# Windowed attention: numerators and denominators in the same rows, division by VectorE, projection one unit behind, three token buffers

## What was changed

The denominators are no longer made by ones in `vx`. A constant operand `dsel` of ones is multiplied with the exponentials in 16 products of 128 columns, so that denominators come in the same rows as the numerators, in columns beside them. Two images are now put into one set of 128 rows: images 2 and 3 take the 16 rows of every 32 that held the denominators, so numerators and denominators have 128 columns each. VectorE inverts the denominators and multiplies, both out of PSUM. ScalarE's copy, the shift product and GpSimd's multiplication are gone. `project` runs one unit behind instead of two; tokens are staged in three buffers instead of two, and a unit's staging stands ahead of the key spread on GpSimd.

```diff
             def sums(u, b):
...
-                for i in range(IMGS):
-                    for e in range(2):
-                        for g in range(4):
-                            h = 2 * g + e
-                            mm = nc.tensor.matmul(po(u)[32 * g:32 * g + 32, WTOK * i:WTOK * i + WTOK], vx[:, b, i, h, :],
-                                                  ex[:, b, i, WTOK * h:WTOK * h + WTOK], start=(e == 0), stop=(e == 1))
+                for i in range(2):
+                    for s in range(2):
+                        for e in range(2):
+                            for g in range(4):
+                                at = 16 - 16 * s + 32 * (NH * (2 * s + i) + 2 * g + e)
+                                nc.tensor.matmul(pnm[32 * g:32 * g + 32, i], vx[:, b, at:at + 32],
+                                                 ex[:, b, 2 * s + i, WTOK * (2 * g + e):WTOK * (2 * g + e + 1)],
+                                                 start=(s == 0 and e == 0), stop=(s == 1 and e == 1))
+                for s in range(2):
+                    for e in range(2):
+                        for g in range(4):
+                            mm = nc.tensor.matmul(pdn[32 * g:32 * g + 32], dsel[:, e, 16 - 16 * s:48 - 16 * s],
+                                                  ex[:, b, 2 * s:2 * s + 2, WTOK * (2 * g + e):WTOK * (2 * g + e + 1)],
+                                                  start=(s == 0 and e == 0), stop=(s == 1 and e == 1))
                 mm.then_inc(a_pv, 1)
...
             for u in range(u0, end):        # TensorE
...
+                    max_scores(u + 1, 1 - b, 3)
+                    values(u + 1, 1 - b, min(u + 3, end))
                 if u > u0:
-                    denominators(u - 1, 1 - b)
-                if u + 1 < end:
-                    values(u + 1, 1 - b, min(u + 3, end))
-                    max_scores(u + 1, 1 - b, 3)
+                    project(u - 1, 1 - b)
                 sums(u, b)
-                if u - 2 >= u0:
-                    project(u - 2, b, min(u + 2, end))
...
-            denominators(end - 1, 1)
+            project(end - 1, 1)
             expand(pe, blk, 0)
-            pe.wait_ge(a_res, end - 2)
-            project(end - 2, 0, end)
             keep_clock(5, 5)
             contract(pe, blk, 0)
             keep_clock(5, 6)
-            project(end - 1, 1, end)
...
-            def sums_copy(u, b):            # ScalarE
-                act.wait_ge(a_pv, u + 1)
-                after(act, a_ots, u - 1)
-                nc.scalar.activation(nd[:, b].rearrange("p i n -> p (i n)"), po(u), ACT.Copy).then_inc(a_nd, 1)
...
+            def divide(u, b):               # VectorE
+                dve.wait_ge(a_pv, u + 1)
+                if u > u0:
+                    dve.wait_ge(a_pr, u)
+                nc.vector.reciprocal(rden[:, b], pdn).then_inc(a_rden, 1)
+                dve.wait_ge(a_rden, u + 1)
+                after(dve, a_pr, u - 1)
+                nc.vector.tensor_tensor(ots[:, b], pnm, rden[:, b], ALU.mult).then_inc(a_ots, 1)
...
-                if u - 3 >= u0:
-                    residual(u - 3)
+                if u - 1 >= u0:
+                    divide(u - 1, 1 - b)
+                if u - 2 >= u0:
+                    residual(u - 2)
...
-                if u - 2 >= u0:
-                    reciprocals(u - 2, b)
                 if u + 1 < end:
                     spread(u + 1, 1 - b)
...
+            for i in range(n):              # GpSimd
+                if i + 3 < n:
+                    stage(u0 + i + 3, (i + 3) // 2, 2 * (u0 + i + 2))
+                if i + 2 < n:
+                    spread(u0 + i + 2, i % 2, u0 + min(i + 4, n))
+                between(i)
```

More of the change, by code:

```diff
@@ L56, in shape_constants @@
     x = p % 32
-    cols["jsel"] = ((x < 16)[:, None] & (x[:, None] % 8 // HD == np.arange(2)[None])).astype(f)
+    cols["jsel"] = (x[:, None] // 16 * 2 + x[:, None] % 8 // HD == np.arange(4)[None]).astype(f)
     sel = np.zeros((P, P), f)
     for r in range(P):
-        if x[r] < 16:
-            sel[8 * (r // 32) + 4 * (x[r] // 8) + r % HD, r] = 1
+        sel[8 * (r // 32) + 4 * (x[r] % 16 // 8) + r % HD, r] = 1
+    dsel = np.zeros((P, 2, 48), f)
+    for e in range(2):
+        for w in range(2):
+            at = 16 + 8 * e + HD * w
+            dsel[WTOK * w:WTOK * w + WTOK, e, at:at + HD] = 1
+    cols["dsel"] = dsel.reshape(P, 96)
     cols["sel"] = sel
@@ L71, in shape_constants @@
     cols["ident"] = np.eye(P, dtype=f)
-    cols["shift"] = (p[:, None] == (p - x + 16 + x % 16)[None]).astype(f)
     tok = np.arange(WTOK)
@@ L190, in build @@
         wv = sb("wv", [P, 2, QUAD, C])
-        wp = sb("wp", [P, 2, 2, C])
+        wp = sb("wp", [P, 2, 2, 2, C])
         w1 = sb("w1", [P, 2, 2, QUAD, C])
@@ L239, in build @@
         ind = sb("ind", [P, 4, P], F32R)
-        vx = sb("vx", [P, 2, 4, NH, 32])
+        vx = sb("vx", [P, 2, 16 + 4 * NH * 32])
+        dsel = const("dsel").rearrange("p (e c) -> p e c", e=2)
         hn = sb("hn", [P, TOK])
-        hs = sb("hs", [P, 2, P])
+        hs = sb("hs", [P, 3, P])
         q32 = sb("q32", [P, 2, 2, WTOK])
@@ L251, in build @@
         e3 = ex[:].rearrange("p b t n -> p (b t) n")
-        nd = sb("nd", [P, 2, 4, WTOK])
-        rden = sb("rden", [P, 2, 4, WTOK])
-        ots = sb("ots", [P, 2, 4, WTOK])
+        rden = sb("rden", [P, 2, 2, WTOK])
+        ots = sb("ots", [P, 2, 2, WTOK])
         s_const = sem("s_const")
@@ L272, in build @@
         (a_hs, a_qk, a_v, a_q32, a_k32, a_qm, a_kb, a_qx, a_vx, a_mx, a_red, a_mt, a_mxx, a_s, a_exp,
-         a_pv, a_nd, a_den, a_rden, a_ots, a_pr, a_res, a_kbd) = [sem("a_" + n) for n in (
-             "hs qk v q32 k32 qm kb qx vx mx red mt mxx s exp pv nd den rden ots pr res kbd".split())]
+         a_pv, a_rden, a_ots, a_pr, a_res, a_kbd) = [sem("a_" + n) for n in (
+             "hs qk v q32 k32 qm kb qx vx mx red mt mxx s exp pv rden ots pr res kbd".split())]
         (n_hi, n_lo, n_mx, n_red, n_m8, n_mt, n_cr, n_g, n_gv, n_s, n_exp, n_pv, n_y, n_z, n_nd, n_rcp, n_tmp,
@@ L449, in last_of_block @@
             return u % UNITS0 == UNITS0 - 1
[L451 to L455, removed]
+        pnm = ps[:, 6, 0:P].rearrange("p (i n) -> p i n", i=2)
+        pdn = ps[:, 6, P:2 * P].rearrange("p (i n) -> p i n", i=2)
         def ppr(u):
-            bank, at = (6, 0) if last_of_block(u) else (0, 3 * P)
-            return ps[:, bank, at:at + P].rearrange("p (w n) -> p w n", w=2)
+            bank = 7 if last_of_block(u) else 6
+            return ps[:, bank, 2 * P:3 * P].rearrange("p (w n) -> p w n", w=2)
         def masked_kind(u):
@@ L487, in values @@
                 after(pe, a_vx, u)
-                nc.tensor.matmul(ps[:, 0, P:2 * P], hs[:, b, :], wv[:, blk].rearrange("p i c -> p (i c)"),
+                nc.tensor.matmul(ps[:, 0, P:2 * P], hs[:, u % 3, :], wv[:, blk].rearrange("p i c -> p (i c)"),
                                  start=True, stop=True).then_inc(a_v, 1)
@@ L493, in queries_keys @@
                 after(pe, a_k32, u)
[L494 to L497, removed]
+                after(pe, a_vx, u - 1 if u > u0 + 1 else u)
+                nc.tensor.matmul(ps[:, 0, 0:P], wq[:, blk].rearrange("p i c -> p (i c)"), hs[:, u % 3, :], start=True, stop=True)
+                nc.tensor.matmul(ps[:, 0, 2 * P:3 * P], wk[:, blk].rearrange("p i c -> p (i c)"), hs[:, u % 3, :],
                                  start=True, stop=True).then_inc(a_qk, 1)
@@ L537, in sums @@
                 pe.wait_ge(a_vx, u + 1)
-                after(pe, a_nd, u)
-                after(pe, a_rden, u - 1)
-                for i in range(IMGS):
+                after(pe, a_ots, u)
+                after(pe, a_res, u - 1)
+                for i in range(2):
[6 more added lines that the diff above has]
+                                                 start=(s == 0 and e == 0), stop=(s == 1 and e == 1))
@@ L546, in sums, with project @@
                 mm.then_inc(a_pv, 1)
-            def denominators(u, b):
-                pe.wait_ge(a_nd, u + 1)
+            def project(u, b):
+                pe.wait_ge(a_ots, u + 1)
                 if not last_of_block(u):
[L551 to L559, removed]
-                for w in range(2):
-                    for i in range(IMGS):
-                        mm = nc.tensor.matmul(ppr(u)[C * i:C * i + C, w, :], wp[:, blk, w, :], ots[:, b, i, :],
-                                              start=True, stop=True)
+                    after(pe, a_res, u)
+                for w in range(2):
+                    for s in range(2):
+                        for i in range(2):
+                            r = slice(C * (2 * s + i), C * (2 * s + i) + C)
+                            mm = nc.tensor.matmul(ppr(u)[r, w, :], wp[:, blk, s, w, :], ots[:, b, i, :],
+                                                  start=True, stop=True)
@@ L666, in values @@
                         op = nc.scalar.activation(
```

(46 more changed lines are left out.)

## The computation

```python
def _block(x, ...):                      # two blocks, the second with shifted windows and a mask
    h = layernorm(x, n1g, n1b)           # windows of 8x8 tokens, 32 channels, 8 heads of 4
    q, k, v = qkv(h)
    attn = softmax(einsum('bhnd,bhmd->bhnm', q * SCALE, k) + bias + mask)
    o = einsum('bhnm,bhmd->bhnd', attn, v) @ pw + pb
    x = x + o
    return x + gelu(layernorm(x, n2g, n2b) @ f1w + f1b) @ f2w + f2b
# then a dense attention over all 1,024 tokens of each image, with a residual
```

## Where the time went without the edit

| What | Value |
|---|---|
| time, median of 3 runs | 289.86 us (289.74 to 291.25) |
| profiled execution, its own time | 289.58 us |
| profiled execution, its span | 287.8 us |
| PE busy | 246.1 us (86%) |
| VectorE busy | 203.6 us (71%) |
| ScalarE busy | 170.7 us (59%) |
| GpSimd busy | 122.1 us (42%) |

### One profiled run, no edit

How to read it: one execution, slowest core, us unless ns; L and a number is a source line. 1 busy time by engine, 2 the same in 40 slices (tenths; PEclk the granted TensorE clock), 3 DMA queues, 4 the chain that set the end, 5 groups by cost and what they waited for, 6 DMA issues and landing times. The chain is left out here.

```text
span 287.8 us, 7176 instructions; the slowest of 8 cores (285.1 to 287.8 us)
## 1 busy us (share of the span) xinstructions
PE 246.1 (86%) x2782; PEld 156.1 (54%) x2782; DVE 203.6 (71%) x317; ACT 170.7 (59%) x404; POOL 122.1 (42%) x148
## 2 busy tenths in 40 slices
PE   0995699988988799956989999989798999999991
PEld 0564566555655467425666666555657654645330
DVE  1276889899997633764889998954459987878313
ACT  1395546656764647744775765584432577777880
POOL 3091869999852121421888989430000001101111
PEclk9998699999999999978999999999999999999998
DMA  6800000000004100000000320000115540000100
GB/s 160 261 6 0 2 0 6 0 2 2 2 2 117 34 0 2 0 0 0 2 3 3 75 68 11 2 3 0 36 41 116 120 110 5 20 19 20 24 14 18
DMA packets 6897, 9.43 MB, mean 33 GB/s; under 512 B 1840, under 2 KB 3920, under 8 KB 6864
## 3 DMA queue, kind: packets, MB, share of 16 engines
q1 hardware_dynamic: 6416, 8.20, 11.8%
q10 hardware_dynamic: 448, 0.79, 1.0%
HBM read 3.06 MB, written 0.52 MB: 12 GB/s over the span
## 5 line engine op out<-in xcount | busy, mean ns | idle before, releaser
L827 POOL TENSOR_TENSOR kbx<-k,cst 64x1024 fp32r<-64x1024 f32 x30 | 62.6, 2089 | 18.3 <-ACT k L643 15.1
L657 ACT ACTIVATE ex<-ps 128x512 f32<-128x512 f32 x64 | 35.0, 601 | 24.5 <-PE ps L532 23.1
L734 DVE TENSOR_REDUCE mneg<-ps 128x8 f32<-128x512 f32 x64 | 42.4, 685 | 8.1 <-PE ps L511 7.1
L1149 DVE TENSOR_REDUCE m<-ps 128x1 f32<-128x512 f32 x64 | 41.0, 678 | 9.8 <-PE ps L1040 9.3
L1040 PE MATMUL ps<-rop,lop 127*128 127x512 f32 (+1 forms) x128 | 42.2, 437 | 1.5 <-DVE rop L1047 0.5
L1224 ACT ACTIVATE ex<-ps 128x512 f32<-128x512 f32 x64 | 35.4, 602 | 9.8 <-PE ps L1040 9.8
L1238 POOL TENSOR_TENSOR tmp<-nd,rcp 128x128 f32<-128x128 f32 x7 | 3.2, 457 | 80.5 <-DVE rcp L1165 80.5
L753 DVE RECIPROCAL rden<-ps 128x256 f32<-128x256 f32 x16 | 28.0, 1750 | 7.4 <-PE ps L552 6.3
L359 PE MATMUL ps<-cst 128*128 128x128 f32 x168 | 25.6, 293 | 7.2 <-DMA cst<-shape_constants 7.2
L1040 PEld LDWEIGHTS ps<-rop,lop 127*128 127x128 f32 (+1 forms) x128 | 21.8, 189 | 17.2 <-DVE m L1149 7.8
L511 PE MATMUL ps<-kbx,qm 128*128 128x512 f32 x64 | 26.0, 446 | 5.1 <-DVE mneg L734 5.0
(11 more groups left out here) (123 smaller groups left out, 406.6 us busy)
## 6 DMA issues: line engine op xcount, KB each, us to landing
kbx<-bmq SPq DMA_DIRECT2D x4, 256.0 KB, 4.3
kbx<-bmq SPq DMA_DIRECT2D x8, 128.0 KB, 3.2
lop<-hi SPq DMA_DIRECT2D x6, 128.0 KB, 2.3
rop<-hi SPq DMA_DIRECT2D x6, 128.0 KB, 2.4
cst<-shape_constants SPq DMA_DIRECT2D x1, 752.0 KB, 12.0
xa<-x_dram ACTq DMA_DIRECT2D x2, 256.0 KB, 7.6
byk<-biases_dram SPq DMA_DIRECT2D x4, 128.0 KB, 9.6
xq<-xb SPq DMA_DIRECT2D x32, 16.0 KB, 1.8
```

The lines of the kernel that those rows point to most:

```text
L657: nc.scalar.activation(ex[:, b, i, :], ps[:, EXP_BANKS[i], :], ACT.Exp).then_inc(a_exp, 1)
L734: nc.vector.tensor_reduce(mneg[:, b, NH * t:NH * t + NH], ps[:, 2 + at % 2, :].rearrange("p (h m) -> p h m", h=NH), AX_X, ALU.max, negate= ...
L827: nc.gpsimd.tensor_tensor(pairs(kbx, b, a)[r], k32[r, b].unsqueeze(2).broadcast_to([64, 2, NH, WTOK]), head8[r].unsqueeze(1).unsqueeze(3). ...
L1149: nc.vector.tensor_reduce(m16[:, i % 2, nb, half:half + 1], ps[:, m % 3, :], AX_X, ALU.max).then_inc(n_red, 1)
```

## On the chip

Change in run time: +2.3%.

The changed kernel took 296.46 us (median of 4 runs, 296.09 to 297.33) beside 290.08 us of the kernel before: ratio 1.0229, 95% interval 1.0198 to 1.0259. The profiled execution took 297.33 us, its span 295.5 us on core 4. First the page's busy times and its line on the transfers that carry instructions.

The account below looks back on a forecast made before the run. VectorE was taken to bound both attention blocks, the limit then passing to TensorE. 4 us from the first block, 1.5 us from the second and about 0.5 us at each block's end made 6.5 us: 283.5 us, between 279.5 and 288.

Parts of the forecast that it names:

- the step of the prediction that lost the most: TensorE in each unit: loses the shift product, about 0.4 us, and gains 16 products of 128 columns, estimated at 0.85 us.
- The limit passes to TensorE, at about 7.1 us: Attention units: TensorE's work rises by 0.4 to 0.5 us, to about 7.1 us without mask, 8 us masked, and bounds.
- the first block's gain: First attention block: a unit falls from 7.8 to about 7.1 us, six times, 4 us.
- The second block falls by about 0.25 us a unit: Second attention block, with five masked units of 8 us: about 0.25 us less a unit, 1.5 us.
- About 0.5 us at each end of a block: Ends of the blocks: the last projection leaves the place between the MLP and the next norm, about 0.5 us each.
- VectorE's part: VectorE in each unit: inversion of 1750 ns becomes about 933 ns plus a multiplication of 250 ns, about 0.57 us less.
- The rival that was named: Division waits for its round's sums, TensorE and VectorE alternate, added products cost 16 times 0.45 us: about 293 us; slower, 0.06.

Follow-up runs that it names:

- the one with 6588: The kernel before with 16 more products of 128 columns in each unit, put ahead of the sums, their results overwritten: 300.27 us, ratio 1.037.
- the one with 6656: The changed kernel with 33 tiny products of one column (132 records on TensorE) put in TensorE's idle time ahead of the first block: 295.83 us.

## Looking back

### Why the prediction was wrong

The forecast was 283.5 us, 6.5 us faster; the change took 296.46 us beside 290.08 us (ratio 1.0229, 1.0198 to 1.0259).

**The main cause: TensorE runs out of instructions.** The denominators, now 16 short products in each unit behind 32 short products for the numerators, make the stretch of short TensorE instructions so dense that in four places TensorE has to wait for the next block of its instructions: 0.8 to 1.7 us from the start of one record in the trace (a weight load or a product) to that of the next inside one run of products, at the same four records on all 8 cores, 5.8 to 6.1 us in all on each. Each pause ends 1.3 to 1.5 us after a transfer of instructions has ended. With 8 long products in place of the 16, and as many columns, the pauses are gone and the kernel takes 289.44 us, 7.0 us less. Of these 7.0 us, about 1 us is not accounted for by the pauses of the traces. With 16 products of half the columns the pauses are back, and the kernel takes 291.40 us where 8 products of the same columns in all take 283.94 us. (These three kernels do not form all the denominators that the result needs; they price the products alone.) With 132 records put ahead of the first block, the pauses of that block moved by three units and stood at records three times 248 away. This is the step of the prediction that lost the most: it counted products by their columns alone, and had no term for the supply of instructions. With the 8 long products, where only the pauses are gone, the change comes out level with the kernel before (ratio 1.0006, 0.9987 to 1.0025); that it does not gain has the next causes.

**"The limit passes to TensorE, at about 7.1 us": right in kind, too small in size.** Without the pauses a unit without mask takes 7.57 us, so the first block's gain, forecast as 4 us, was about 1 us. The columns were sized well: 0.85 us was estimated for the 16 products, and taking half of their columns away shortens a unit by 0.44 us. What was left out are TensorE's waits inside a unit. It has two banks of PSUM for the scores of the maxima, and the third and fourth product wait until VectorE has read the first and second. In the changed kernel these waits are about 0.20 and 0.35 us in a unit: the first as TensorE's trace gives it, the second because the third and fourth product take 1.00 us together where the first two take 0.63 us.

```profile
72.34 0.63 PE L511 MATMUL ps<-kbx,qm 128*128 128x512 f32 x2
...
73.62 1.00 PE L511 MATMUL ps<-kbx,qm 128*128 128x512 f32 x2 [0.20 <-DVE mneg L724]
```

Without these 0.55 us the 7.57 us measured leave 7.0 us of work, near the 7.1 us of the forecast. The forecast added up TensorE's work as if nothing in its order waited for VectorE. Filling the second wait with the product for the values did not help (295.87 us): that product has to wait for ScalarE's copy of the keys, which in the trace ended 0.1 us before the product began.

**"The second block falls by about 0.25 us a unit": it did not.** A masked unit has four more products of 512 columns on TensorE, and takes 8.48 us without pauses; before, VectorE had hidden part of them. Six units of this block took 49.04 us with 8 long products (from 136.87 to 185.91 us by the spreads of maxima) and 46.67 us in the kernel before (from 138.47 to 185.14 us). So these six units lost 2.4 us, while five units of the first block fell by 0.2 us each. The unit ahead of the six fell from 15.49 to 14.30 us, and so the block as a whole lost 1.2 us. The forecast's sum was off too: by its own 8 and 7.1 us these six units, four of them masked, come to 46.2 us, which is 0.5 us less than before and not 1.5 us.

**"About 0.5 us at each end of a block": not at the first, more at the second.** From the last spread of maxima of the first block to the first of the second, the kernel before takes 33.38 us and the run with 8 long products 33.49 us. The last projection was moved away from the place between the MLP and the next norm, but TensorE now has the added products ahead of the norm's factors; that these cancel was not shown. From the last spread of the second block to the end of the span, dense attention included, the time fell from 102.65 to 101.41 us.

**VectorE's part was right.** The division takes 953 and 291 ns in place of 1750 ns, and the spread of maxima, outside the first two units of a block, no longer takes up to 2.26 us beside GpSimd's key spread, but 0.69 to 0.98 us. That time turned into VectorE's waiting for TensorE: from 35 to 185 us it stands idle 8.4 us ahead of the inversion and 14.0 us ahead of the maxima.

**The rival that was named, division waiting for the sums so that the engines take turns and the time is 293 us, had the right side and not the cause.** In the kernel before, with its old order of division and the 16 products added alone, the time was 300.27 us: the order of the division was not needed to lose. And in the trace of the change, from 45 to 190 us, TensorE waits for the product of the division once, for 0.2 us; its waits for VectorE inside a unit are those for the maxima. What the rival had right is that the added products come onto the path whole: half of their columns are worth 0.44 us in each unit.

What stays open: why a block of instructions is asked for so late. In the traces of the change the transfers that end the pauses start 64 to 145 records ahead of the place where TensorE stops. On core 4 TensorE is through those records 1.1 to 1.5 us after the transfer began, and goes on 2.2 to 2.9 us after it began. Also open is why 22 of the 26 blocks cause no such stop. Whether more can be fetched ahead was not tried.

### What to carry to other kernels

Count instructions as well as columns where TensorE is near its limit: long runs of short products can cost more than their columns, and a stop with no semaphore at the same record on every core, just behind a transfer of instructions, is the sign of it. Fewer, longer products for the same result are then worth trying first. Where work moves from an engine that is full to the next, add that engine's waits inside one round to its work, since its queue runs in order.

### What the runs showed of the hardware that was not expected

- TensorE's wait for instructions is short and fixed in place: 0.8 to 1.7 us in the changed kernel, up to 1.9 us in the runs made from it, ending 1.2 to 1.6 us after a transfer of 16,384 bytes of kind "instruction" ends, in places about 250 records apart. The profile shows it only as "issue".
- Kernels with 5564 records of TensorE (the kernel before) and 6012 (8 products for the denominators in a unit) had no such stop, the three with 6524 (16 products) had four on each core, the one with 6588 had two or three of 0.7 to 1.2 us, and the one with 6656 three or four of 0.8 to 1.6 us.
- VectorE's spread of maxima of 512 elements takes 0.69 us alone and 2.06 us in one unit after another when GpSimd's key spread runs beside it; where the two fall beside each other decides it.
